# First-table copies ahead of a wait, and the adjacency pieces placed among the four probability chunks, in a two-layer graph kernel

**Trace summary.** The page is one execution under the profiler, slowest core; times in us unless marked ns, Lnnn a source line. Parts: engine busy times, 40 slices in busy tenths (PEclk is TensorE's granted clock), DMA queues, the critical chain, the costliest instruction groups (busy, mean ns, idle before and its releaser), DMA issues. The chain is left out here.

```text
span 4087.3 us, 67140 instructions
## 1 busy us (share of the span) xinstructions
PE 3307.7 (81%) x18323; PEld 2606.7 (64%) x18436; DVE 3304.6 (81%) x10200; ACT 1914.8 (47%) x2544; POOL 2922.3 (71%) x3105
## 2 busy tenths in 40 slices
PE   3565578888888888888888888888888888888889
PEld 2444456666666666666676666766666666666667
DVE  6877788878888889888888888888888888887755
ACT  3222235454554545545455444554454554445356
POOL 5777777777777777777777777777777777777700
PEclk9767689999999999999999999999999999999999
DMA  7545666667666776667766676666766667666533
GB/s 253 172 155 160 176 211 206 206 198 219 219 205 204 198 229 213 206 205 196 230 212 205 204 196 231 212 205 201 226 206 211 204 198 215 198 201 186 162 112 110
DMA packets 331379, 812.55 MB, mean 199 GB/s; under 512 B 67940, under 2 KB 199783, under 8 KB 298215
## 3 DMA queue, kind: packets, MB, share of 16 engines
q0 software_dynamic: 147456, 402.85, 35.1%
q1 hardware_dynamic: 131078, 359.98, 24.9%
q10 hardware_dynamic: 52704, 48.00, 3.5%
HBM read 756.02 MB, written 54.53 MB: 198 GB/s over the span
## 5 line engine op out<-in xcount | busy, mean ns | idle before, releaser
L449 POOL DMA_INDIRECT rows<-table,picks x2688 | 2549.8, 949 | 818.9 <-issue 817.6
L1037 PE MATMUL pt_ps<-gather_h,one_hot 128*128 128x256 f32 x4096 | 960.9, 395 | 38.5 <-DVE one_hot L565 38.4
L962 PE MATMUL att_ps<-wh,prob_t 128*128 128x257 f32 (+1 forms) x4096 | 983.0, 383 | 4.5 <-ACT prob_t L847 3.7
L551 DVE TENSOR_TENSOR update_ps<-update_ps,rows 128x256 f32<-128x256 f32 x2816 | 963.8, 417 | 0.0
L1037 PEld LDWEIGHTS pt_ps<-gather_h,one_hot 128*128 128x128 f32 x4096 | 798.7, 198 | 200.4 <-issue 63.7
L962 PEld LDWEIGHTS att_ps<-wh,prob_t 128*128 128x128 f32 x4096 | 750.7, 193 | 99.5 <-ACT prob_t L847 7.9
L449 POOL DMA_INDIRECT rows<-first_table,picks x384 | 364.4, 949 | 148.2 <-issue 116.4
L924 PE MATMUL nbr_ps<-ident_b,nbr_sign 128*128 128x128 bf16 x2048 | 177.1, 236 | 359.9 <-ACT nbr_sign L795 333.9
L924 PEld LDWEIGHTS nbr_ps<-ident_b,nbr_sign 128*128 128x128 bf16 x2048 | 138.7, 105 | 409.0 <-issue 222.2
L884 ACT ACTIVATE h<-x,ln_shift,ln_scale 128x256 f32<-128x256 f32 x128 | 76.8, 600 | 679.6 <-DVE ln_shift L759 679.6
L1030 PE MATMUL update_ps<-w_sb,ha_t 128*128 128x256 f32 x1024 | 308.0, 453 | 89.0 <-ACT ha_t L879 89.0
(11 more groups left out here) (107 smaller groups left out, 4363.9 us busy)
## 6 DMA issues: line engine op xcount, KB each, us to landing
adj_pick<-adj SPq DMA_DIRECT2D x128, 1024.0 KB
adj_att<-adj SPq DMA_DIRECT2D x128, 1024.0 KB, 5.2
rows<-table,picks POOLq DMA_INDIRECT x2688
x_upd<-x SPq DMA_DIRECT2D x128, 128.0 KB, 5.3
x_rows<-x ACTq DMA_DIRECT2D x128, 128.0 KB
x_att<-x_rows SPq DMA_DIRECT2D x128, 128.0 KB
out<-result ACTq DMA_DIRECT2D x128, 128.0 KB
gather_h<-table SPq DMA_DIRECT2D x28, 512.0 KB, 6.0
```

Source lines behind the costliest of these rows:

```text
L449: pool.indirect_dma_start(out=rows[:, slot, i * CH:(i + 1) * CH], out_offset=None, in_=first_table if "f" in stages else table, in_offset= ...
L551: written[i % 2] = done(dve.tensor_tensor(half, half, place, ALU.max))
L962: last = pe.matmul(att_ps[:, 0:CH + 1], prob_t[:, q, j, :], wh[:, bass.ds(place, 1), :], start=node_tile == 0, stop=node_tile == TILES_PER ...
L1037: last = pe.matmul(row_ps, one_hot[:, node_tile, :], gather_h[:, node_tile, :], start=node_tile == 0, stop=node_tile == TILES_PER_GRAPH - 1)
```

**Starting point.**

| what | value |
|---|---|
| time, median of 3 runs | 4090.09 us (4089.39 to 4091.35) |
| the profiled execution: its time, its span | 4089.43 us, 4087.3 us |
| TensorE (PE) busy | 3307.7 us, 81% |
| VectorE (DVE) busy | 3304.6 us, 81% |
| ScalarE (ACT) busy | 1914.8 us, 47% |
| GpSimd (POOL) busy | 2922.3 us, 71% |
| gathers (line 449), busy and idle just before them | 2914.2 us, 967.1 us |
| mean granted TensorE clock | 0.924 |

**Task.**

```python
# layer 0
h = jnp.maximum(_layernorm(x), 0.0)
scores = jnp.where(adj != 0, -jnp.arange(N), -jnp.inf)
vals, idx = jax.lax.top_k(scores, 25)
feats = jax.vmap(lambda x, i: x[i])(h, idx)
feats = jnp.where((vals > -jnp.inf)[..., None], feats, -jnp.inf)
agg = feats.max(axis=2)
agg = jnp.where((degree <= 25)[..., None], jnp.maximum(agg, 0.0), agg)
x = x + jax.nn.relu(jnp.concatenate([h, agg], -1) @ W0 + b0)
# layer 1
h = jnp.maximum(_layernorm(x), 0.0)
wh = h @ W1
e = leaky_relu((wh @ a1)[:, :, None] + (wh @ a2)[:, None, :], 0.2)
e = jnp.where(adj > 0, e, NEG_BIG)
x = x + jax.nn.softmax(e, axis=2) @ wh
```

**Patch.** SyncE: the copies of the first tiles into `first_table`, and the weight loads behind them, stand at the head of step 0, ahead of the adjacency load of tile 2 and of the load of tile 18. ScalarE: in each step with both parts, the sign comes after the first probability chunk's copy and after the middle part of the scores, and the two squares after the copies of chunks 1 and 2. TensorE: the half transposes come after the multiplications of chunk 0 and chunk 1, each one place later. The byte sums keep their place.

```diff
             def step(k, slot, stages):
                 nrm, upd, mask, mul = k + NORM_LEAD, k - UPDATE_LAG, k - MASK_LAG, k - MULTIPLY_LAG
+                if at(k, 0):
+                    first_transfers()
                 if at(k, 1):
                     graph_stored(0)
...
-                if at(k, 0):
-                    first_transfers()
                 if at(k, 1):
                     second_transfers()
...
-                if "b" in stages:
-                    make_sign(k + 2)
                 if "m" in stages:
                     copy_chunk(0)
-                if "b" in stages:
-                    square_half(k + 2, 0)
                 if "s" in stages:
                     hold(act, rest_made, split + 1)
...
+                if "b" in stages:
+                    make_sign(k + 2)
                 if "a" in stages and "c" not in stages:
                     relu()
                 if "m" in stages:
                     copy_chunk(1)
                 if "b" in stages:
-                    square_half(k + 2, 1)
+                    square_half(k + 2, 0)
                 if "c" in stages and "t" in stages:
                     relu()
                 if "m" in stages:
                     copy_chunk(2)
+                if "b" in stages:
+                    square_half(k + 2, 1)
+                if "m" in stages:
                     copy_chunk(3)
...
                     transpose_chunk(0)
-                if "b" in stages:
-                    transpose_half(k + 2, 0)
                 if "a" in stages and ("c" in stages) == ("t" in stages):
                     score()
...
                     multiply_chunk(0)
                 if "b" in stages:
-                    transpose_half(k + 2, 1)
+                    transpose_half(k + 2, 0)
                 if "m" in stages:
                     transpose_chunk(2)
                     multiply_chunk(1)
+                if "b" in stages:
+                    transpose_half(k + 2, 1)
+                if "m" in stages:
                     transpose_chunk(3)
                     multiply_chunk(2)
```

**Effect.** The edit hardly moved the run time (-0.24%).

| what | before | after |
|---|---|---|
| median of 10 runs | 4089.4 us | 4080.01 us |
| lowest to highest | 4087.9 to 4093.49 us | 4077.47 to 4083.51 us |
| the profiled execution: its time, its span | 4089.43, 4087.3 us | 4083.51, 4081.4 us |
| first gather, last gather (start) | 41.68, 3890.4 us | 30.77, 3885.4 us |
| VectorE idle for gathered rows, ahead of the list copy | 293.4 us | 337.4 us |

The ratio is 0.9976 (95% interval 0.9967 to 0.9984), so the kernel is 9.4 us faster by the medians, and between 6.5 and 13.5 us by the interval. By the ratio that is 0.24%; the interval reaches down to 0.16%. The profiled execution of after is the slowest of its ten, which matters when the two traces are laid beside each other.

What follows compares the result with a forecast made beforehand. GpSimd's stream of indirect gathers was taken to bound the kernel. An earlier first gather gains 11.5 us and the moved pieces zero: 4090.1 - 11.5 = 4078.6, stated as 4079 us, range 4075 to 4084.

Steps and rivals of the forecast that it cites:

- What bounds the kernel: GpSimd's indirect gathers, 24 for each of 128 tiles, held by other engines 1.5 us in all; the 196 us drain only shifts.
- The start: First gather, held by the copies into the first table, was to move from 41.7 to 30.1 us, a gain of 11.5 us.
- The step that missed: Before the first gather: last copy issued by 27.8 us, landing 2.3 us as now, first list of picks ready at 29.65.
- The second tile's picks: At the second tile: picks named at 53.3 us before the change, needed at 60, should be there in time.
- The sum: Whole kernel: 4090.1 - 11.5 = 4078.6 us, stated as 4079 us.
- The forecast of a gain over 0.2%: Whole kernel: a time below 4081.9 us, chance 0.86; within 0.2% 0.10, slower 0.04.
- The middle: Pieces moved among the probability chunks: given zero, since VectorE waits 2.3 us a step for gathered rows.
- The strongest way to the other side: Later sign delays chunk copies, pushing some 108 steps past 30 us: adds 54 us, giving 4133 us; chance of slower 0.04.
- The room in a step: VectorE's wait for gathered rows, 201.2 us in 61 of 87 steps, read as 2.3 us of room a step.
- A later estimate from it: Kernels with 20 gathers a tile: loop about 27.8 us a step before, 27.3 after; times 40 to 70 us apart.

**Why the prediction was right, and where a step of it was off.**

**The main cause.** The kernel is bound by GpSimd's 3072 gathers, about 1.25 us each, and the change makes them start 10.9 us earlier, at 30.77 instead of 41.68 us. With the first-table copies moved alone the kernel took 4078.68 us against 4089.71 us, the whole of the gain; with the adjacency pieces moved alone it took 4088.97 us, no difference that can be measured. The prediction said 4079 us by this cause, and 4080.01 us was measured against 4089.4 us.

**What bounds the kernel: right.** It was argued that no other engine holds the gathers and that what follows them only shifts. VectorE held them for 1.5 us in all before and 1.2 us after. From first to last gather it was 3848.8 us before and 3854.7 us after, and the rest of the span behind the last gather's start was 196.9 and 196.0 us.

**The start: right in what held it, 0.7 us off in size.** The first gather was forecast at 30.1 us, from the last copy's issue at 27.8 us plus a landing of 2.3 us. The copies did as forecast (issued by 27.81 us), but the first gather came at 30.77 us, and the trace puts its wait down to the list of picks, finished at 29.73 us. The step that missed took the list as ready "just before" and so harmless, and took the whole 2.3 us between the last copy's issue and the first gather as the copy's landing. Before, the last copy had landed at 40.77 us, 1.4 us after its issue, and the gather started 0.9 us after that. This 0.9 us follows whatever is waited for last: after, the last copy landed at 29.24 us, the list was ready 0.5 us later, and between the list's end and the first gather there was 1.04 us. The earlier start is worth 10.9 us and not 11.5 (by the forecast's own numbers, 41.7 - 30.1, it would have been 11.6). The second tile's picks were to be there in time, and were: they are named at 51.32 us, and the tile's gathers begin at 61.11 us without a wait.

**The sum: 9.4 us against 11.5 us.** The start was overvalued by 0.6 us. Another 1.5 us lies between the earlier start (10.9 us) and the medians' difference, inside the interval of 6.5 to 13.5 us; that the total still came within about 1 us of the forecast says nothing about so small a term. The forecast of a gain over 0.2% holds by the ratio (0.24%), though the interval reaches down to 0.16%. The profiled execution shows how such a gap can arise: its gathers took 3854.7 us from first to last, against 3848.8 us before and 3849.5 and 3850.5 us in the kernels with the copies alone and with the pieces alone. That is 2 ns a gather, times 3072, in the slowest of ten executions. Whether the whole change has a cost of its own there was not tested: its ratio of 0.9976 to the kernel before is not told apart from that of the kernel with the copies moved alone (0.9974, 0.9964 to 0.9985).

**The middle: right that it adds nothing, for the stated reason.** The prediction gave the pieces moved among the probability chunks zero, since VectorE waits 2.3 us a step for gathered rows and what they save or cost is hidden within that. Two more kernels uncovered what is hidden: with 20 gathers a tile instead of 24 (four picks of each node left out, VectorE's work kept), the old order took 3861.52 us and the new one 3693.83 us. Of this, about 11 us is the start. The other 154 us arose in the steps with both parts, about 1.45 us in each of some 108, and none in the steps ahead of them; some 0.25 us of a step's gain may be the granted clock (0.99 against 0.98), by an estimate from TensorE's busy time. The pieces do have a worth, and with 24 gathers a tile the gathers hide it.

**What was feared did not come.** The strongest way to the other side was a step pushed past 30 us by the later sign. It went the other way: TensorE's wait for the sign (192.0 us from 1000 to 3400 us, in the kernel with 20 gathers and the old order) fell to 0.9 us, and the wait for a chunk's copy that replaced it cost 123.6 us. With 24 gathers it is the same exchange: 196.1 us for the sign between 1000 and 3600 us before, 0.2 us for it and 122.0 us for the copy after. The prediction had looked at what the later sign delays, the chunk copies, and not at what it sets free, the scores that stood behind it in TensorE's order.

**The room in a step was read wrongly.** VectorE's idle time for rows gave 2.3 us of room before and 2.7 us after. With 20 gathers a step from the 20th on took 28.4 us in the old order and 27.0 us in the new one, against 30.1 us with 24: 1.7 and 3.1 us of room, at a granted clock of 0.98 and 0.99 where the kernels with 24 gathers had 0.95 to 0.96. The idle time told 0.4 us of the 1.45 us, and even that is near its own scatter: between 1000 and 3600 us it was 201.2 us before, 219.4 us with the copies alone, 224.0 us with the pieces alone and 237.3 us with both. Nothing in the predicted time hung on this. A later estimate from it did: the two orders with 20 gathers were to differ by 40 to 70 us and differ by 167.7 us.

**What to carry to other kernels.**

When one engine's stream runs without a hold from its first instruction to its last, only its start, its own length and what follows it count: look for what its first instruction waits for, and for a queue in which that work stands behind a wait that it doesn't need. A better order of the other engines then shows as more idle time and no time saved; to learn what it is worth, shorten the stream, for instance by leaving out some of it, and time both orders. After removing the last wait of a start, look for the next one at once: here the list of picks became ready 0.5 us after the last copy had landed, so placing the copies earlier still could bring nothing while the list stands where it is.

**What the runs showed of the hardware.**

A gather's row on GpSimd is not its data. In the trace of the kernel after, the last gather starts at 3885.45 us and ends at 3886.40 us, and VectorE, which waits for it, goes on only at 3890.88 us. The timeline there:

```profile
3885.45 0.95 POOL L449 DMA_INDIRECT rows<-table,picks  x1 [0.30 <-issue]
...
3890.88 0.76 DVE L548 SCALAR_TENSOR_TENSOR update_ps<-update_ps,rows 128x256 f32<-128x256 f32 x2 [5.61 <-DMA rows<-table,picks]
```

The Trainium skill, in "Perfetto Trace Analysis", section "DMA Instruction — SWDGE (GPSIMD)", says that the end which the profiler reports for such an instruction is the end of writing the descriptors and not of moving the data. This trace agrees: 4.5 us lie between the row's end and the reader's start. So the stream that bounds this kernel is the making of gathers, 0.95 us and a gap of 0.30 us each, and that length hardly changes from kernel to kernel: its median was 946 or 947 ns with 24 gathers a tile and with 20.

A gather that had to wait starts later than 0.30 us after its release. The first gather started 0.91 to 1.03 us after the last thing it waited for in all six kernels. In the two kernels with 20 gathers, where VectorE's maximum held the gathers of some hundred tiles, a held gather started 0.85 us after the maximum's row had ended, in the median.

A transfer in SyncE's queue stands behind the waits ahead of it, whether it needs them or not. The same 16 copies were issued in 8.16 us before and in 8.18 us after, but 11.6 us earlier once the load that waits for tile 1's sign no longer stood in front of them.
